# A small state-space tower: scaling the first residual per block of heads and placing it in PSUM with TensorE

### What does this kernel compute?

```python
h = s4d_kernel(log_dt, C=x, B, inv_A_real, A_imag, L=1024)   # 32 x 128 heads x 1024
h = h + tower(layernorm(h))
h = h + experts(layernorm(h))

def tower(x):                          # per sequence: 128 positions x 1024
    h = x @ Win.T + bin                # 128 x 128, the residual stream
    for layer in range(4):
        y = silu(layernorm(h, ln1))
        y = sconv(y, p, last_conv)     # y_t = p*y_{t-1} + ..., p complex, per channel
        h = h + y * sc_lin
        y = layernorm(h, ln2)
        h = h + silu(y @ W1.T + b1) @ W2.T + b2     # 128 -> 512 -> 128
    return layernorm(h, lnl) @ Wout.T + bout

def experts(x):                        # x @ W_base.T + b_base, and the two best of
    ...                                # 8 experts of rank 16, weighted by a softmax
```

### What was edited?

VectorE scales a whole block of 128 rows at a time, in its own row order, into `res[:, b]`; TensorE then puts it into each sequence's PSUM stream by multiplying with 32 columns of the identity (`placed`), behind `late_means(1)`, and the streams are read from PSUM from the first norm on. The last batch is evicted from PSUM directly into the block, and `kt` is copied from there. In the tower's slots the third of the four outer products goes ahead of the scan's addition, and each piece of the hidden layer has a bank of its own until the last step. In the slot `LAST_PAIR0 + 1` the normalisation of the step goes ahead of the final norm of the first pair, on VectorE and on GpSimd.

```diff
-LATE_BANK = 6
+LATE_BANK = 4
-def hidden_at(f):
-    return HIDDEN[f // 2], f % 2 * P
+def hidden_at(k, f):
+    return ((1, P), (4, 0), (5, 0), (0, P))[f] if k < NL * C - 1 else (HIDDEN[f // 2], f % 2 * P)
...
+        def evicted_last(half, heads, bank):
+            _, src = evicted(BATCHES - 1, half, heads, bank)
+            dst = in_block(kblk, BATCHES - 1)[half * FINE:(half + 1) * FINE, :, :, heads]
+            return dst.rearrange("p a c h -> p h a c"), src
...
 # GpSimd, slot
-                if t == LAST_PAIR0 + 1:
-                    front_rstd(0)
...
                     tt(rs[:, t % 2, w], ve[:, t % 2, w], powers[:, 0, w], ALU.pow).then_inc(t_rs, 1)
+                if t == LAST_PAIR0 + 1:
+                    front_rstd(0)
...
 # ScalarE, projected and the eviction
                 if s == BATCHES - 1:
                     act.wait_ge(s_evd, 1)
-                a(in_block(kblk, s), kt[:, :, :, h0:h0 + GH], ACT.Copy).then_inc(s_kb, 1)
-                if s < BATCHES - 1:
+                    a(kt[:, :, :, h0:h0 + GH], in_block(kblk, s), ACT.Copy).then_inc(s_kb, 1)
+                else:
+                    a(in_block(kblk, s), kt[:, :, :, h0:h0 + GH], ACT.Copy).then_inc(s_kb, 1)
                     a(in_block(ksq, s), kt[:, :, :, h0:h0 + GH], ACT.Square).then_inc(s_sq, 1)
...
-                        act.wait_ge(t_w1, FC * k + f // 2 * 2 + 2)
+                        act.wait_ge(t_w1, FC * k + (f + 1 if k < NL * C - 1 else f // 2 * 2 + 2))
...
 # VectorE
-            def block_residual(b, sequences):
-                for c in sequences:
-                    p = slice(c * BLOCK, (c + 1) * BLOCK)
-                    ins = stt(res[b * BLOCK:(b + 1) * BLOCK, c, :], psum[p, PROJECTED[b], 0:D], rsk[p, 3, b:b + 1],
-                              binb[p, :], ALU.mult, ALU.add)
-                ins.then_inc(s_res, 1)
+            def block_residual(b):
+                stt(res[:, b, :], psum[:, PROJECTED[b], 0:D], rsk[:, 3, b:b + 1], binb[:], ALU.mult,
+                    ALU.add).then_inc(s_res, 1)
...
             fold_squares(3)
-            for b in range(NB - 1):
-                block_residual(b, [1])
             block_variances(1)
-            for b in range(2):
-                block_residual(b, [2])
-
             dve.wait_ge(s_krs, 2)
-            block_residual(NB - 1, [0])
+            block_residual(NB - 1)
...
 # VectorE, slot
-                for b, c in PIECES_IN.get(t, ()):
-                    block_residual(b, [c])
+                if t == LAST_PAIR0 + 1:
+                    front_statistics(0)
+                for n in reversed(norms):
+                    normalise(t, *n)
                 if t == LAST_PAIR0 + 1:
                     front_norm(0)
-                for n in reversed(norms):
-                    normalise(t, *n)
...
                 if t + 1 < C:
-                    block_residual(NB - 1, [t + 1])
                     statistics(t + 1, 0)
-                if t == LAST_PAIR0:
-                    front_statistics(0)
...
 # TensorE
             late_means(0)
             project(NB - 1)
             squares(NB - 1)
+            def placed(c, blocks):
+                for b in blocks:
+                    ins = mm(psum[b * BLOCK:(b + 1) * BLOCK, STREAM[c], 0:D], ident[:, c * BLOCK:(c + 1) * BLOCK],
+                             res[:, b], start=True, stop=(b == NB - 1), skip_group_check=True)
+                if NB - 1 in blocks:
+                    ins.then_inc(s_placed, 1)
             late_means(1)
+            pe.wait_ge(s_kve, 1)
+            pe.wait_ge(s_res, NB - 1)
+            placed(0, range(NB - 1))
+            pe.wait_ge(s_res, NB)
+            placed(0, [NB - 1])
+            for c in range(1, C):
+                placed(c, range(NB))
...
 # TensorE, slot
-                    outer(last, (0, 1))
+                    outer(last, (0, 1, 2))
                 if k is not None:
                     c, lay, u = seqs[k]
-                    if lay == 0:
-                        pe.wait_ge(s_res, FREED[c])
-                        wait(pe, w_sums, 2 if STREAM[c] == LATE_BANK else 0)
-                        mm(psum[:, STREAM[c], 0:D], ident[:], res[:, c], start=True, stop=False, skip_group_check=True)
...
                 if last is not None:
-                    outer(last, (2, 3))
+                    outer(last, (3,))
```

More of the change, by code:

```diff
@@ L40 @@
 SCALING = 32 / RK
-WHOLE = (9, 12, 15, 16)
-FREED = (9, 14, 15, 16)
-PIECES_IN = {0: ((2, 2), (0, 3)), 1: ((1, 3), (2, 3))}
-LATE_BANK = 6
+LATE_BANK = 4
 LATE_CHUNKS = (1, 4, 6, A)
@@ L267, in build_program @@
         s_dq, s_dvm, s_kp, s_ev, s_evd = (sem("g_" + n) for n in ("dq", "dvm", "kp", "ev", "evd"))
-        s_wmean, s_wneg, s_wcen, s_winc, s_kb, s_sq, s_proj, s_fold, s_stat, s_cm, s_m2, s_kve, s_krs, s_res = (
-            sem("p_" + n) for n in ("wmean", "wneg", "wcen", "winc", "kb", "sq", "proj", "fold", "stat", "cm", "m2", "ve", "rs", "res"))
+        s_wmean, s_wneg, s_wcen, s_winc, s_kb, s_sq, s_proj, s_fold, s_stat, s_cm, s_m2, s_kve, s_krs, s_res, s_placed = (
+            sem("p_" + n) for n in ("wmean", "wneg", "wcen", "winc", "kb", "sq", "proj", "fold", "stat", "cm", "m2", "ve", "rs", "res", "placed"))
         s_tab, s_tanh = sem("t_tab"), sem("t_tanh")
@@ L617, in _ @@
                 for half in range(2):
-                    dst, src = evicted(s, half) if s < BATCHES - 1 else evicted(s, half, UPPER)
+                    dst, src = evicted(s, half) if s < BATCHES - 1 else evicted_last(half, UPPER, ROTATED[s % 4])
                     ins = a(dst, src, ACT.Copy)
@@ L657, in slot @@
                     for f in range(FC):
-                        bank, at = hidden_at(f)
-                        act.wait_ge(t_w1, FC * k + f // 2 * 2 + 2)
+                        bank, at = hidden_at(k, f)
+                        act.wait_ge(t_w1, FC * k + (f + 1 if k < NL * C - 1 else f // 2 * 2 + 2))
                         a(hid[:, u, f], psum[:, bank, at:at + H], ACT.Silu, bias=vec(B1 + lay * FC + f)).then_inc(t_hid, 1)
@@ L926, in _ @@
             for b in range(NB - 1):
-                block_residual(b, [0])
+                block_residual(b)
             dve.wait_ge(s_kp, last + 2)
             for half in range(2):
-                dst, src = evicted(last, half, LOWER, SPARE)
+                dst, src = evicted_last(half, LOWER, SPARE)
                 ins = v.tensor_copy(dst, src)
@@ L934, in _ @@
             dve.wait_ge(s_ev, last + 1)
-            mine = kt[:, :, :, last * GH:(last + 1) * GH]
+            mine = in_block(kblk, last)
             tt(in_block(ksq, last), mine, mine, ALU.mult).then_inc(s_sq, 1)
             fold_squares(3)
-            for b in range(NB - 1):
-                block_residual(b, [1])
             block_variances(1)
-            for b in range(2):
-                block_residual(b, [2])
             dve.wait_ge(s_krs, 2)
-            block_residual(NB - 1, [0])
+            block_residual(NB - 1)
             dve.wait_ge(s_tanh, 1)
             def stream(k, w):
-                return res[:, k] if w == 0 and k < C else psum[:, STREAM[k % C], 0:D]
+                return psum[:, STREAM[k % C], 0:D]
             def statistics(k, w):
@@ L957, in statistics @@
                 if w == 0 and k < C:
-                    dve.wait_ge(s_res, WHOLE[c])
+                    dve.wait_ge(s_placed, c + 1)
                 elif w == 0:
@@ L1055, in front_x0 @@
                 bank = wout_bank(half)
+                dve.wait_ge(s_kb, BATCHES)
                 dve.wait_ge(f_wo, half + 1)
@@ L1251, in late_means @@
             def late_means(i):
+                if i == 0:
+                    pe.wait_ge(s_res, 1)
                 ins = column_means(range(LATE_CHUNKS[i - 1] if i else 0, LATE_CHUNKS[i]), LATE_BANK, LATE_COLUMNS)
@@ L1260, in project @@
                     pe.wait_ge(s_winc, 1)
-                pe.wait_ge(s_kb, 4 * (b + 1))
+                if b < NB - 1:
+                    pe.wait_ge(s_kb, 4 * (b + 1))
+                else:
+                    pe.wait_ge(s_kb, 4 * (b + 1) - 1)
+                    pe.wait_ge(s_ev, BATCHES)
+                    pe.wait_ge(s_evd, 1)
                 for k in range(A):
@@ L1300, in turned, with hidden @@
                 nc.tensor.transpose(psum[:, w, 0:H], xn[:, w, u], ident[:]).then_inc(t_tp[w], 1)
-            def hidden(k):
+            def hidden(t, k):
                 c, lay, u = seqs[k]
                 pe.wait_ge(t_s[1], k + 1)
+                if k == 0:
+                    pe.wait_ge(w_sums, 2)
                 for f in range(FC):
-                    bank, at = hidden_at(f)
-                    if f % 2 == 0:
-                        wait(pe, t_hid, FC * (k - 1) + f + 2 if k else 0)
+                    bank, at = hidden_at(k, f)
+                    if bank == 0:
+                        pe.wait_ge(t_s[0], min(t, NL * C))
                     mm(psum[:, bank, at:at + H], w1[:, lay, f * P:(f + 1) * P], zb[:, u], start=True,
@@ L1324, in slot @@
```

(2 more changed lines are left out.)

### What did one profiled run look like?

The page is one execution under the profiler, slowest core; times in us unless marked ns, Lnnn a source line. Parts: engine busy times, 40 slices in busy tenths (PEclk is TensorE's granted clock), DMA queues, the critical chain, the costliest instruction groups (busy, mean ns, idle before and its releaser), DMA issues.

```text
span 234.4 us, 4455 instructions; the slowest of 8 cores (233.1 to 234.4 us)
## 1 busy us (share of the span) xinstructions
PE 206.2 (88%) x1566; PEld 177.6 (76%) x1566; DVE 195.8 (84%) x515; ACT 133.7 (57%) x342; POOL 77.2 (33%) x123
## 2 busy tenths in 40 slices
PE   0559995998989899779999999989899999999991
PEld 0534575988989897348888888878799999899890
DVE  4999999999999997898898898863979795776851
ACT  5989997897483847357788878754250210301000
POOL 7850000000000001354878788779140120310400
PEclk9999999799999999999999999999999999999997
DMA  4999991000000000000000000000000300202002
GB/s 105 294 309 335 287 366 43 0 3 0 3 3 0 3 1 4 1 0 0 0 3 1 3 1 0 3 1 0 0 3 0 89 3 0 89 4 89 0 0 89
DMA packets 5861, 12.53 MB, mean 53 GB/s; under 512 B 592, under 2 KB 3536, under 8 KB 5328
## 3 DMA queue, kind: packets, MB, share of 16 engines
q1 hardware_dynamic: 5840, 12.26, 16.9%
HBM read 10.16 MB, written 2.10 MB: 52 GB/s over the span
## 4 chain that ended last, share of the span: by engine, by line
PE 58%; DVE 24%; ACT 5%; DMA 4%; issue 4%; SPq 1%; POOL 1%; POOLq 0%; DVEq 0%; ACTq 0%
PE psum L1386 7%; PE psum L1388 7%; PE psum L1387 7%; PE psum L1179 5%; PE psum L1247 4%; DMA wraw<-wcat_t 4%; PE psum L1248 4%; PE psum L1317 3%; DVE scan_c L997 3%; DVE much_d L312 3%; DVE fine_d L315 3%; PE psum L1343 3%; ACT act_s L681 3%; PE psum L1263 3%; DVE scan_s L1001 2%
## 5 line engine op out<-in xcount | busy, mean ns | idle before, releaser
L1247 PE MATMUL psum<-much_d,fine_d 128*64 128x64 f32 x256 | 32.3, 229 | 2.7 <-DVE much_d L883 2.7
L1386 PE MATMUL psum<-wbh,xh 128*128 128x324 f32 (+1 forms) x96 | 33.4, 348 | 0.9 <-DVE xl L1080 0.9
L1388 PE MATMUL psum<-wbh,xl 128*128 128x324 f32 (+1 forms) x96 | 32.5, 338 | 0.0
L1387 PE MATMUL psum<-wbl,xh 128*128 128x324 f32 (+1 forms) x96 | 32.5, 338 | 0.0
L1248 PE MATMUL psum<-much_d,fine_d 128*64 128x64 f32 x256 | 31.6, 226 | 0.0
L1247 PEld LDWEIGHTS psum<-much_d,fine_d 128*64 128x64 f32 x256 | 26.0, 142 | 4.2 <-DVE much_d L883 3.5
L435 POOL TENSOR_TENSOR rsk<-rsk,powers 128x3 f32<-128x3 f32 (+1 forms) x2 | 1.4, 716 | 79.0 <-DVE rsk L897 79.0
L619 ACT ACTIVATE kt<-psum 64x256 f32<-64x256 f32 (+1 forms) x32 | 18.9, 592 | 14.5 <-PE psum L1248 14.3
L1248 PEld LDWEIGHTS psum<-much_d,fine_d 128*64 128x64 f32 x256 | 26.0, 143 | 0.0
L461 POOL TENSOR_TENSOR wbl<-wraw,wbh 128x580 fp32r<-128x580 f32 x16 | 22.6, 1416 | 5.2 <-DVE scan_s L1009 4.7
L1317 PE MATMUL psum<-w,hid 128*128 128x128 f32 x128 | 21.3, 291 | 0.5 <-ACT hid L661 0.5
(11 more groups left out here) (248 smaller groups left out, 506.8 us busy)
## 6 DMA issues: line engine op xcount, KB each, us to landing
wraw<-wcat_t SPq DMA_DIRECT2D x4, 1160.0 KB, 15.2
w<-w_t SPq DMA_DIRECT2D x2, 1024.0 KB, 23.2
out<-h SPq DMA_DIRECT2D x8, 162.0 KB, 4.2
out<-h SPq DMA_DIRECT2D x4, 188.0 KB, 2.8
winm<-win_t SPq DMA_DIRECT2D x1, 512.0 KB, 6.3
woraw<-wout_t SPq DMA_DIRECT2D x1, 512.0 KB, 13.0
lbraw<-lora_b SPq DMA_DIRECT2D x1, 512.0 KB, 13.3
bbase<-bbase_in SPq DMA_DIRECT2D x1, 512.0 KB, 14.5
```

Source lines behind the costliest of these rows:

```text
L1247: mm(o, fine_d[:, s % DB, 0, h], much, start=True, stop=False)
L1386: mm(dst, xh[:, u, k, :], wbh[:, k, o:o + n], start=(k == 0), stop=False)
L1387: mm(dst, xh[:, u, k, :], wbl[:, k, o:o + n], start=False, stop=False)
L1388: return mm(dst, xl[:, u, k, :], wbh[:, k, o:o + n], start=False, stop=(bank == 4 and k == A - 1))
```

### How fast was the old version?

| | us |
|---|---|
| median of 3 runs | 235.85 (235.81 to 236.12) |
| profiled execution, its own time | 236.22 |
| its span, slowest core | 234.4 |
| PE busy | 206.2 (88%) |
| VectorE busy (DVE) | 195.8 (84%) |
| ScalarE busy (ACT) | 133.7 (57%) |
| GpSimd busy (POOL) | 77.2 (33%) |
| chain that ended last: PE / DVE / ACT | 58% / 24% / 5% |

### What did the forecast say?

The prediction took one ring through ScalarE, VectorE and TensorE to set the tower's steady slots. From 235.85 us it took 1.6 for steady turns, net 0 for the start and 1.3 for the end: 232.95, forecast 233.0, between 231.4 and 235.1.

### Faster or slower?

Faster: a run takes 1.5% less time than it did.

| | before | after |
|---|---|---|
| median, us (the same chip) | 235.94 (4 runs) | 232.38 (4 runs) |
| ratio, 95% interval | | 0.9848 (0.9831 to 0.9865) |
| span of the slowest core, us | 234.4 | 230.7 |
| DVE busy, us | 195.8 | 192.0 |
| PE busy, us | 206.2 | 200.6 |

A forecast was written before the change was run, and what follows sets the result against it.

The forecast's parts named there:

- the steady turns: Tower's twelve steady slots: moving one outer product ahead of the additions gains some 0.1 to 0.15 us each, 1.6 us together.
- the start: Tower's start: VectorE's 16 residual pieces become four, TensorE gets 16 placing products, 3.5 us together; counted as no net gain.
- the end: Tower's end: the last normalisation no longer stands behind the first pair's final statistics and xz; all that follows gains 1.3 us.
- The ring that sets a slot: Steady slots: act_s, VectorE's product, scans and scalings, TensorE's additions and transpose, zb, next act_s; 3.43 us a turn.
- The gain of a turn: Steady slot: transpose comes 0.22 us earlier, but ScalarE finishes zb first, leaving some 0.1 to 0.15 us.
- room for the product: Steady slot: TensorE has about 0.3 us to spare ahead of the additions, an estimate, for one moved outer product.
- net 0: Tower's start: first transpose comes 1.6 us late behind the placing products; VectorE's shorter slots 0 to 3 give that back.

### Why the direction and the sum were right, and each of the three sizes was off

The forecast was 233.0 us (231.4 to 235.1); the time was 232.38, from 235.94 on the same chip. **The main cause is the one outer product that moved ahead of the scan's addition**: with it alone put back behind the addition the kernel took 235.24 us, ratio 0.9960 to the kernel before against 0.9848 with the whole change, which is 2.6 of the 3.6 us.

The sum came nearer than its terms, in part by luck: the forecast had 1.6 us for the steady turns, nothing for the start and 1.3 for the end; the traces show 2.5, 0.6 and 0.7, so that an end priced too high made up for part of what the other two were priced too low.

- **The ring that sets a slot was named rightly.** The forecast had act_s, VectorE's scans and scalings, the additions to the stream, a transpose, zb and the next act_s on ScalarE as the ring. Its parts, from the timelines (us, start to start):

| kernel | act_s to scan's addition | addition to zb | zb to next act_s | slot |
|---|---|---|---|---|
| before | 1.98 | 0.89 | 0.56 | 3.43 |
| changed | 2.04 | 0.83 | 0.36 | 3.23 |
| changed, outer product put back | 1.99 | 0.89 | 0.55 | 3.43 |
| changed, hidden pieces two to a bank | 2.22 | 0.76 | 0.36 | 3.34 |
| changed, no b2 on TensorE | 2.00 | 0.87 | 0.36 | 3.23 |

From act_s to zb it is 2.87 to 2.88 us in all kernels but the one with the pieces two to a bank (2.98), whatever stands on TensorE ahead of the addition. There VectorE holds the ring: the second scan's addition starts 0.17 to 0.18 us after VectorE's second scaling before the change, with it, and without b2; with the pieces two to a bank it comes 0.32 us after. What the moved product shortened is the last part, from zb to the next act_s.

- **The gain of a turn was mis-sized.** The forecast said that ScalarE's zb would end after the earlier transpose and hold act_s back, so that a turn gains only 0.1 to 0.15 us of the product's 0.22, 1.6 us in twelve turns. It took zb's row length, 0.46 us, as the time until act_s may start. Measured, act_s starts 0.36 us after zb's start, so the two rows overlap by 0.10 us. ScalarE hardly held it: act_s starts about 0.06 us after its transpose ends, where it started 0.04 us after it before the change. The trace before had shown such overlaps: four SiLUs whose rows last 0.36 to 0.38 us took 1.14 us together. A turn gains 0.56 - 0.36 = 0.20 us, and twelve turns 2.5 us. The Trainium skill, in "ScalarE: Activation LUTs", section "What ACT_TABLE_LOAD costs", says that back-to-back ACTIVATEs overlap by about 93 ns; the trace agrees with 0.10 us.
- **That TensorE had room for the product was right, but only with the other half of the edit.** The forecast saw about 0.3 us of room; by the trace before it was 0.22 (0.33 from the last outer pass to the addition, start to start, less 0.11 for the pass), just the product's length, and the first addition slipped by 0.05 us, which cost nothing. The forecast didn't price the banks of the hidden pieces. With the pieces two to a bank, and ScalarE waiting for both, the kernel took 234.13 us (ratio 0.9907): the third SiLU comes too late for the moved product, the scan's addition slips to 2.22 us after act_s, and a turn gains 0.09 us instead of 0.20. Which of the two matters, the bank or the wait, was not separated. The banks without the moved product gave nothing (3.43 us).
- **The start: the forecast of "net 0" failed on taking the placing products one behind the other.** It put 16 of them at 0.22 us each, 3.5 us, and the first transpose 1.6 us late. They took 1.08 us together, because four neighbours write four different groups of 32 rows: four passes start within 0.02 us of each other, and the next four, to the same four groups, 0.11 us later. With three products in a row to the same rows they took 1.81 us, and passes to the same rows again started 0.11 us apart. So the first act_s comes only 0.7 us late (counted from the same point on VectorE) and VectorE's shorter slots more than give that back: the fifth act_s is 0.5 us earlier than with the old residual. In time, the old residual and the old way of the last batch, with slot, banks and end as changed, took 233.08 us, ratio 0.9863, which the interval doesn't tell from the changed kernel. The Trainium skill, in "TensorEngine Tiling (Array Packing)", section "Key Properties", says that different tiles can execute weight loads and matmuls in parallel; the trace agrees, with four passes to four groups of rows starting within 0.02 us.
- **The end: the forecast of 1.3 us was too large.** It saw that the step's last normalisation stood behind the final norm's xz, and let all that follows come earlier by as much. But the output products wait for the final norm, and xz did not start earlier: 4.90 us after the last act_s with the old order and 4.94 with the new one, held by GpSimd's rsf in both. Only its transposes, which stand behind the step's in TensorE's queue, came 0.66 us sooner. The output product came 8.8 us after the last act_s before, 8.5 with everything but the new order, 8.0 with it. The order gave 0.5 us in the trace and 0.2 us, within the noise, in the time (233.02 us without it).

TensorE has little room left in the new slot: from the hidden layer's second pass to the first addition its passes follow each other every 0.11 us, and that addition starts 0.11 us after VectorE's first scaling ends instead of 0.05. With 0.22 us less on TensorE (b2 left out) the slot still stayed at 3.23 us, so VectorE's scalings, and not its queue, set it. What stays open is the rest of the end: about 0.3 of its 0.7 us came without the new order. With the outer product alone put back the output product came 0.2 us later (8.2 instead of 8.0 after the last act_s), which accounts for part of that.

### What carries over to other kernels?

Cut the ring of a steady stage into start-to-start pieces between the same instructions, and price a reorder by the piece it shortens: lengths of rows on one engine overstate how long the next one has to wait. An instruction moved into another queue's idle time needs its inputs there too, so look for what has to come earlier for it. Work taken off an engine counts where that engine ends the wait: VectorE lost 4 us of busy time at the start here, and the time lost 0.6.

### What did the runs show of the hardware that was not expected?

- Products with 32 columns of weights to different groups of PSUM rows ran four at a time: 32 passes of 128 columns in 1.08 us, four starting within 0.02 us and the next four 0.11 us later. With 12 of the 16 products in runs to the same rows they took 1.81 us: passes to the same rows start 0.11 us apart there too, and runs to different rows overlap. A pass with 128 columns of weights also takes 0.11 us here (half of a product's 0.22), so the narrow weights alone made no pass cheaper.
- VectorE's zl, a subtraction in the first pair's final norm (two operands in SBUF, 128 x 256), took 0.43 us before, 0.56 with the end's order undone and 0.69 with the change. It ran beside GpSimd's subtraction of the weights for about 0.04, 0.28 and 0.40 us of that. In the changed kernel and in all six experiments zl ended 0.28 us after GpSimd's row ended, whether it had started about 0.28 or 0.40 us before that end. The Trainium skill, in "GPSIMD Engine Reference", section "Specifications", says that GpSimd shares its SBUF interfaces with VectorE instructions of two SBUF inputs; the three rows go that way, but no run here took the subtraction away.
